# Averaging weights loaded first, weight preparation on GpSimd, wider spreading tiles and later folds in a fused normalise-and-convolve kernel

## The edit

It does these things:
- **Start.** The averaging weights (256 columns of the constants) are loaded by a DMA of their own with its own semaphore; the first `sum_ref` waits for them and the first strip of x only. The other constants and a ready-made `tapsel` come in two more DMAs. The total of half 0 moves from ScalarE to VectorE (`first_total`); ScalarE's totals now also wait for the count of those before. `stt` and `stw` are made on GpSimd (`projections`), behind the first fold. `zbias` is taken behind the maxima.
- **rouse.** Eight matmuls whose result is overwritten run on TensorE between the second reference and the first gates.
- **GpSimd's fold** in the odd half stands behind the second addition of quarters.
- **sum_ref** in the even half stands in the third group's place, behind `spread`; its copy on VectorE and the wait for it move along.
- **spread** on 32x128 tiles: 12 matmuls for 48, with the four column shifts of the selector side by side.
- **Second bank set.** In the last half, group 1 of `conv_c` goes to `ab_ps`; the groups' waits are one addition less there.

```diff
+            def projections():
+                flat = stw[:].rearrange("p k m -> p (k m)")
+                nc.gpsimd.tensor_tensor(stt[:], mask_t, bk.to_broadcast([P, 96]), ALU.mult).then_inc(t_masked, 1)
+                nc.gpsimd.tensor_tensor(flat, mask_s, wk.to_broadcast([P, 96]), ALU.mult).then_inc(s_masked, 1)
+                pool.wait_ge(t_masked, 1)
+                pool.wait_ge(s_masked, 1)
+                nc.gpsimd.tensor_tensor(flat, flat, stt[:], ALU.add).then_inc(stw_ready, 1)
...
-            pool.wait_ge(w_loaded, 64)
+            pool.wait_ge(w_loaded, 80)
             fold_weights(0)
+            projections()
...
                 if ahead:
                     sum_quarter(t + AHEAD, 1)
+                    sum_quarter(t + AHEAD, 2)
                 if k == 1 and n + 1 < N:
                     fold_weights(n + 1)
                 if ahead:
-                    sum_quarter(t + AHEAD, 2)
                     sum_quarter(t + AHEAD, 3)
...
-            nc.scalar.dma_start(const_sb[:], const_d).then_inc(w_loaded, 16)
+            nc.scalar.dma_start(const_sb[:, 0:SEL], const_d[:, 0:SEL]).then_inc(avg_loaded, 16)
             nc.scalar.dma_start(vec_sb[:], vec_d).then_inc(w_loaded, 16)
             nc.scalar.dma_start(wf_sb[:], wf_d).then_inc(w_loaded, 16)
             nc.scalar.dma_start(w1_sb[:], w1_d).then_inc(w_loaded, 16)
+            nc.scalar.dma_start(const_sb[:, SEL:NCONST], const_d[:, SEL:NCONST]).then_inc(w_loaded, 16)
+            nc.scalar.dma_start(tapsel[:], tapsel_d).then_inc(w_loaded, 16)
...
             def total(h):
                 early = h < EARLY
+                wait(act, totalled, h)
...
             for h in range(HALVES):
                 square(h, 0)
                 square(h, 1)
-                total(h)
+            total(1)
...
+            def first_total():
+                dve.wait_ge(summed, 2)
+                nc.vector.tensor_reduce(stats[:, 0, 0:1], sums[0][:], AX.X, ALU.add).then_inc(totalled, 1)
...
-            weights()
             take_ref(0)
             for h in range(HALVES):
                 for j in range(3):
                     strip_maximum(h, j)
             pool_maxima(0)
+            first_total()
+            take_zbias()
             take_stats(0)
...
+            def rouse():
+                for u in range(2):
+                    for q in range(CHUNKS):
+                        last = nc.tensor.matmul(ab_ps[q * CM:(q + 1) * CM, u, 0:5 * WID], w1_sb[:, 0:CM],
+                                                x_sb[:, 0, 0:5 * WID], start=True, stop=True)
+                last.then_inc(roused, 1)
+                pe.wait_ge(roused, 1)
...
-                        for q in range(CHUNKS):
-                            last = nc.tensor.matmul(ab_ps[32 * q:32 * q + 32, c, 0:TPIX].rearrange(
-                                                        "p (r w) -> p r w", w=WID),
-                                                    sel[rows, q, kw, :], s_sb[rows, :, kw:kw + WID],
-                                                    start=(kw == 0), stop=(kw == 2))
+                        last = nc.tensor.matmul(ab_ps[:, c, 0:TPIX].rearrange("p (r w) -> p r w", w=WID),
+                                                sel[rows, kw, :], s_sb[rows, :, kw:kw + WID],
+                                                start=(kw == 0), stop=(kw == 2))
...
             def conv_c(h, g):
+                to = c_banks(h, g)
...
-                    last = nc.tensor.matmul(c_ps[:, q, 0:GPIX], tapw[rows, :],
+                    last = nc.tensor.matmul(to[:, q, 0:GPIX], tapw[rows, :],
...
-                wait(pe, c_added, GROUPS * (t - 1) + 1)
+                if ab:
+                    wait(pe, c_added, GROUPS * (t - 1) + 1)
                 if k == 1 and n + 1 < N:
                     pe.wait_ge(mean_ready, n + 2)
-                if k == 0 and n + 2 < N:
-                    sum_ref(n + 2)
                 if c:
                     conv_c(t - 1, 1)
                 if ab:
                     spread(t)
-                wait(pe, c_added, GROUPS * (t - 1) + 2)
+                wait(pe, c_added, GROUPS * (t - 1) + (2 if ab else 1))
...
+                if k == 0 and n + 2 < N:
+                    sum_ref(n + 2)
                 if k == 0 and n < N:
                     sum_tapw(n)
```

More of the change, by code:

```diff
@@ L118, in conv_kernel @@
         f_zeroed = sem("f_zeroed")
+        avg_loaded = sem("avg_loaded")
         w_loaded = sem("w_loaded")
-        masked = sem("masked")
+        s_masked = sem("s_masked")
+        t_masked = sem("t_masked")
         stw_ready = sem("stw_ready")
-        tapsel_init = sem("tapsel_init")
         zb_summed = sem("zb_summed")
@@ L182, in group, with c_banks @@
             return half(h).rearrange("p (q w) -> p q w", q=CHUNKS)[:, :, g * GPIX:(g + 1) * GPIX]
+        def c_banks(h, g):
+            return ab_ps if h == STEPS - 1 and g == 1 else c_ps
         def stored(h):
@@ L418, in add @@
                 part = group(h, g)
-                nc.vector.scalar_tensor_tensor(part, c_ps[:, :, 0:GPIX], zbias[:], part, ALU.add,
+                nc.vector.scalar_tensor_tensor(part, c_banks(h, g)[:, :, 0:GPIX], zbias[:], part, ALU.add,
                                                ALU.add).then_inc(c_added, 1)
-            weights()
             take_ref(0)
@@ L538, in sum_tapw @@
                                  ).then_inc(tapw_summed, 1)
-            pe.wait_ge(w_loaded, 64)
+            pe.wait_ge(avg_loaded, 16)
+            sum_ref(0)
+            pe.wait_ge(w_loaded, 80)
+            pe.wait_ge(ref_ready, 1)
             nc.tensor.matmul(zb_ps, wf_sb[:], vec_sb[0:CM, 3:4], start=True, stop=True
@@ L548, in _ @@
             sum_ref(1)
+            rouse()
             pe.wait_ge(ref_ready, 2)
@@ L561, in _ @@
                     pe.wait_ge(tapsel_ready, n + 1)
+                if k == 1 and n + 2 < N:
+                    pe.wait_ge(ref_ready, n + 3)
                 if k == 1 and n + 1 < N:
@@ L577, in _ @@
                     spread(t)
-                wait(pe, c_added, GROUPS * (t - 1) + 2)
-                if k == 0 and n + 2 < N:
-                    pe.wait_ge(ref_ready, n + 3)
+                wait(pe, c_added, GROUPS * (t - 1) + (2 if ab else 1))
                 if k == 1 and n + 1 < N:
                     sum_gates(n + 1)
+                if k == 0 and n + 2 < N:
+                    sum_ref(n + 2)
                 if k == 0 and n < N:
@@ L587, in _, with box_taps @@
                     conv_c(t - 1, 2)
+def box_taps():
+    out = np.zeros((CM, CHUNKS, 32), np.float32)
+    out[:, :, BOX] = 1.0
+    return out.reshape(CM, CHUNKS * 32)
 def constants():
@@ L599, in constants @@
             for kw in range(3):
-                sel[:, 8 * kh + 2 * q, q, kw, 3 * kh + kw] = 1.0
-                sel[:, 8 * kh + 2 * q + 1, q, kw, BOX] = 1.0
+                sel[:, 8 * kh + 2 * q, kw, q, 3 * kh + kw] = 1.0
+                sel[:, 8 * kh + 2 * q + 1, kw, q, BOX] = 1.0
     out[:, SEL:SEL + 384] = sel.reshape(P, 384)
     for q in range(CHUNKS):
-        out[0:CM, SELT + 32 * q + BOX] = 1.0
         for kh in range(3):
@@ L627 @@
         "const_in": constants(),
+        "tapsel_in": box_taps(),
     }
```

25 lines of the change are left out of this document (8 added, 17 removed).

## The computation

```python
def _gn(v, G=32, eps=1e-5):                 # 32 groups of 4 channels
    ...
f = relu(conv1x1(x, w1, b1))                # 128 -> 32 channels
pooled = x.reshape(N, C, 3, 32, 3, 32).max(axis=(3, 5))
g = relu(conv1x1(pooled, w1, b1))
W_dyn = wk * g + bk                         # [n, ., 32, 3, 3], one filter per image
y = conv3x3(f, W_dyn) + b_adap              # one group per image
return x + conv1x1(y, w_fuse, b_fuse)       # x here: the input; above: _gn(input)
```

## Baseline

| | |
|---|---|
| runs | median 801.64 us (800.58 to 802.25, 3 runs) |
| profiled execution | 803.64 us; span from first to last instruction 801.8 us |
| busy: PE, DVE, ACT, POOL | 651.1, 684.6, 571.8, 580.0 us (81, 85, 71, 72%) |
| transfers | 304 MB, 379 GB/s over the span |
| mean granted TensorE clock | 0.954 of full speed |
| chain that ended last | DMA 28%, DVE 19%, PE 19%, POOL 16% |

### One profiled run, no edit

The page is one execution under the profiler, slowest core; times in us unless marked ns, Lnnn a source line. Parts: engine busy times, 40 slices in busy tenths (PEclk is TensorE's granted clock), DMA queues, the critical chain, the costliest instruction groups (busy, mean ns, idle before and its releaser), DMA issues.

```text
span 801.8 us, 25099 instructions
## 1 busy us (share of the span) xinstructions
PE 651.1 (81%) x11138; PEld 293.2 (37%) x11138; DVE 684.6 (85%) x582; ACT 571.8 (71%) x706; POOL 580.0 (72%) x545
## 2 busy tenths in 40 slices
PE   0388888898788889888878888889878878988894
PEld 0133333343333334333333433334433433433341
DVE  3658889999898998898999978898989989899954
ACT  2887777778777777877777777777887767688630
POOL 5466897787789777788877758877868886687700
PEclk9998999999999999999999979999999999999996
DMA  9944999999999999999999989999999999999557
GB/s 370 429 177 208 397 406 387 399 412 411 405 409 406 393 403 397 404 410 411 415 406 395 403 348 409 394 387 403 421 405 410 398 418 374 391 406 420 221 243 275
DMA packets 21036, 304.24 MB, mean 379 GB/s; under 512 B 2337, under 2 KB 4033, under 8 KB 4929
## 3 DMA queue, kind: packets, MB, share of 16 engines
q1 hardware_dynamic: 20448, 302.00, 91.8%
q10 hardware_dynamic: 480, 0.64, 0.2%
HBM read 151.64 MB, written 150.99 MB: 377 GB/s over the span
## 4 chain that ended last, share of the span: by engine, by line
DMA 28%; DVE 19%; PE 19%; POOL 16%; issue 8%; ACT 5%; SPq 1%; POOLq 0%; DVEq 0%; ACTq 0%
DMA x_sb<-x_in 28%; DVE x_sb L419 13%; POOL sums L243 11%; PE c_ps L513 6%; PE ab_ps L489 5%; DVE strip_max L381 5%; ACT f_sb L323 3%; PE ab_ps L480 3%; PE ab_ps L501 3%; PE c_ps L520 2%; POOL sm L260 1%; DVE tapw L412 1%; ACT fields L334 1%; POOL w_fold L267 1%; ACT sums L314 1%
## 5 line engine op out<-in xcount | busy, mean ns | idle before, releaser
L419 DVE SCALAR_TENSOR_TENSOR x_sb<-c_ps,zbias,x_sb 128x1536 f32<-128x1536 f32 x192 | 346.5, 1805 | 13.6 <-PE c_ps L513 13.6
L381 DVE TENSOR_REDUCE strip_max<-x_sb 128x3 f32<-128x1536 f32 x192 | 333.3, 1739 | 0.0
L243 POOL TENSOR_TENSOR sums<-sums,x_sb 128x1152 f32<-128x1152 f32 x120 | 317.2, 2643 | 7.1
L306 ACT ACTIVATE squares<-x_sb,ref 128x2304 bf16<-128x2304 f32 x128 | 283.0, 2211 | 13.0 <-DVE ref L392 10.9
L513 PE MATMUL c_ps<-fields,tapw 32*128 32x384 f32 x1536 | 190.7, 545 | 24.9 <-DVE x_sb L419 22.8
L480 PE MATMUL ab_ps<-x_sb,w_fold 128*32 128x480 f32 (+2 forms) x1536 | 164.6, 545 | 10.0 <-ACT fields L334 7.4
L489 PE MATMUL ab_ps<-f_sb,stw 128*32 128x294 f32 x1536 | 123.8, 461 | 54.2 <-ACT f_sb L323 54.2
L243 POOL TENSOR_TENSOR sums<-x_sb 128x1152 f32<-128x1152 f32 x60 | 158.5, 2642 | 0.0
L501 PE MATMUL ab_ps<-s_sb,const_sb 32*32 32x288 f32 x6144 | 151.8, 423 | 2.1 <-issue 1.7
L314 ACT ACTIVATE sums<-sums 128x1152 f32<-128x1152 f32 (+1 forms) x64 | 78.0, 1219 | 81.5 <-POOL sums L243 81.5
L334 ACT ACTIVATE fields<-ab_ps 128x1152 f32<-128x1152 f32 x64 | 72.4, 1132 | 86.2 <-PE ab_ps L501 86.2
(11 more groups left out here) (42 smaller groups left out, 261.0 us busy)
## 6 DMA issues: line engine op xcount, KB each, us to landing
x_out<-x_sb SPq DMA_DIRECT2D x63, 2304.0 KB, 10.0
x_sb<-x_in SPq DMA_DIRECT2D x62, 2304.0 KB, 15.9
x_sb<-x_in SPq DMA_DIRECT2D x6, 768.0 KB, 9.8
x_out<-x_sb SPq DMA_DIRECT2D x3, 768.0 KB, 4.7
const_sb<-const_in ACTq DMA_DIRECT2D x1, 545.5 KB, 6.0
w_sb<-w_in ACTq DMA_DIRECT2D x1, 64.0 KB, 9.3
vec_sb<-vec_in ACTq DMA_DIRECT2D x1, 2.5 KB, 7.5
wf_sb<-wf_in ACTq DMA_DIRECT2D x1, 16.0 KB, 7.7
```

The costliest lines, as they stand in the source:

```text
L243: nc.gpsimd.tensor_tensor(to, quarter(h, 0) if j == 1 else to, quarter(h, j), ALU.add).then_inc(summed, 1)
L306: nc.scalar.activation(squares[:], half(h)[:, j * QPIX:(j + 1) * QPIX], ACT.Square, bias=ref[:, m % NX:m % NX + 1], scale=-1.0, accum_out= ...
L381: nc.vector.tensor_reduce(strip_max[:, p, :], blocks, AX.XY, ALU.max).then_inc(maxed, 1)
L419: nc.vector.scalar_tensor_tensor(part, c_ps[:, :, 0:GPIX], zbias[:], part, ALU.add, ALU.add).then_inc(c_added, 1)
```

## Timing with the edit

The kernel now needs 4.7% less time.

The changed kernel takes 765.46 us (median of 4 runs, 758.85 to 769.53), the kernel before 801.94 in the same runs: a ratio of 0.9527, with a 95% interval of 0.9446 to 0.9607. The profiled execution took 769.53 us, its span is 767.7, so it is the slowest of the four. The four lie 10.7 us apart; a difference of 1 or 2 us between two single traces therefore says little.

The account below looks back on a forecast made before the run. It took the middle as bound by landing loads at 23.23 us per image and, in stretches, GpSimd's sums at 23.72. 803.64 -9.0 -14.9 -3.2 -1.4 -0.6 = 774.5; the runs' median 2.0 lower: 772.5 us, range 766 to 780.

Parts of the forecast that it names:

- The start: Up to the first load behind a store (load 8): issued 9.0 us earlier, bounds 6.5 and 10.5.
- The rousing matmuls: At the start, ahead of the first convolution on TensorE: a gain of 1.0 us, bounds 0 and 1.9.
- Store 0 to store 1: At the start: 14.1 us between these stores, 3.3 us less with GpSimd's fold later, bounds 2.5 and 4.
- Fold later, reference later, in the middle: In the middle: pace from 23.75 to 23.2 us per image over 27 images, 14.9 us less, bounds 0 and 23.
- Where DMA is full this buys a deeper queue, not pace: In the middle: moving the reference to the third group shortens its loop from 6.9 to 3.7 us without improving pace.
- nothing in the trace but the fold's wait makes the slower chain: In the middle: only GpSimd's wait behind the fold makes the 23.72 us chain; argued against an unchanged pace.
- a pace under 22.8: In the middle: a sign that would show the prediction wrong, against its pace of 23.2 us per image.
- The reference at the last landing, spreading and banks: At the end: 3.2 us less for the later reference, 1.4 for spreading, 0.6 for second banks.
- What was to show it: Signs throughout: statistics at 23 to 25 us, load 8 at 65 to 69, DMA share 0.99 or more, 404 to 412 GB/s.
- The middle keeps its pace: Rival, in the middle: images stay at 23.75 us, the 14.9 us are not gained, 787.4 us; chance 0.20.
- the slower clock: Rival, in the middle: TensorE falls to half clock behind its long wait; 851 us at a quarter of the work; chance 0.07.
- DMA gives more: Rival, in the middle: the deeper queue lets pace fall to VectorE's 21.9 us per image, 737 us; chance 0.07.

Follow-up runs that it names:

- a_fold: The kernel before with one part of the change alone, GpSimd's fold moved behind the second quarter; 801.81 us, ratio to before 0.9973.
- u_ref: The changed kernel with the reference matmul, its copy and its wait back in the second group of the even half; 785.32 us.
- u_start: The changed kernel with the old order of the start and no rousing matmuls, but still six weight loads; 774.07 us.
- u_bank: The changed kernel without the second bank set and with the old waits in the last two steps; 767.42 us.
- u_spread: The changed kernel with spreading back on 32x32 tiles, 96 instructions for 24; 766.63 us.
- g_noref: The changed kernel with images 2 to 31 reusing the first two images' references, so no reference matmul or its load wait in the loop; 755.26 us.
- d_copy: The changed kernel's SyncE loads and stores alone, all computation left out, output a copy of the input; 709.53 us, one run.

## Looking back

### Why the prediction came out as it did

The total was near (772.5 for 765.46), half a microsecond outside the forecast's own range of 766 to 780 and inside the wider one from 762. But one of its steps was wrong, and the term that rested on it was too small; an end that gave less than taken hid part of that.

**What bounds the kernel: read too simply.** The prediction saw two chains, 23.23 and 23.72 us per image, and took the first, through a landing load, for what the transfers can do and the second, through GpSimd's sums, for the stall. a_fold's chain and the share of 0.70 in u_ref show that the first was a stall too: a loop of load, reference, spreading, store, load, in which the transfers run dry.

**The start: right in size, -9.6 for -9.0, partly by luck.** Statistics at 23.19, just ahead of the 23.4 to 24.6. The rousing matmuls gave 1.7 us at the convolution (4.02 to 2.29), near their upper bound; weight preparation cost 0.5 as taken (convolution 1.78 us behind the fold's last multiplication at 27.23, before 1.32). Store 0 came 5.9 us earlier, though these three sum to 7.2 (5.9-0.5+1.7, rounded). The other 1.3 went at half 1: its convolution starts 7.2 us earlier (39.81 for 46.98), but behind TensorE's wait of 2.85 us for ScalarE it ran at half clock (0.50 from 39.8 to 45 us; before, 0.85 from 44 to 50) and took 4.06 us for 2.92, its output matmuls 1.33 for 1.19. So what rousing brings on balance is not shown. Store 0 to store 1 fell from 14.1 to 10.4, a little more than the 3.3 taken. Three parts a little better than taken and one loss that was not foreseen make the sum. u_start shows that what the start loses reaches the end.

**Fold later, reference later, in the middle: the step that failed.** "Where DMA is full this buys a deeper queue, not pace" is wrong, and so is "nothing in the trace but the fold's wait makes the slower chain". The fold alone gave no pace; the reference alone gave 0.33 us per image, and both 0.86. Undone in the changed kernel, the reference costs 0.64 per image and the fold 0.10 (0.25 by the ratios). The table of loops says why: each edit shortens one loop and is worth what the other loop then allows. The term, -14.9, became -22.7. Counted as the prediction counted, from landing to landing over 27 images, it is -21.8 (23.66 to 22.86 per image): load 8 of the kernel before lands at 90.2, not at about 88, so its pace was not 23.75 and the term should have been smaller still. Two things made it too small. The pace of 23.2 was that of a loop that the change itself was about to shorten; and its lower bound, 22.9 from a rate of 412, took a rate for a limit that was an average over pauses: 406 GB/s at a share of 0.99 of the earlier trace rows were read off a queue with 2.2 transfers in it. By the prediction's own words a pace under 22.8 would be wrong, and it is 22.77.

**The reference at the last landing, spreading and banks: -1.8 for -5.2.** After's profiled end, 75.4 us, is longer than those of u_bank and u_spread, 73.2 and 73.1, so a single trace tells this sum only to some 2 us; by the others it is about -4. In the prediction's own cut, from half 62's landing to the end, before has 72.7 us, u_ref 71.8 and after 69.1: -3.6 in all, and 2.7 for the later reference, which was taken at 3.2. Of the other parts, the banks' 0.6 is 0.2, for the reason given, transfers in the way. Spreading came out at 1.63 us for the predicted 1.7. By the speedups in the Trainium skill (TensorE: Matmul & The Clock Gate, Part 3) the prediction's estimate was 0.86 of the old time; measured are 0.71, and the measurement decides. That its time counts nothing in the middle held for the changed kernel (u_spread); with either loop in place it counted 0.36 and 0.39 us per image.

**What was to show it.** Held: statistics, load 8 at 66.2, spreading, share 1.00. In part: GpSimd's wait for the means is 2.0 us on average (62.5 over 32) but up to 7.0; ScalarE's wait for the sums is down to 25.3 us, at most 0.9 at a time, but not gone. Missed: the rate is above 404 to 412; the reference waits for a load in 15 images only, GpSimd's first quarter in 25; the last addition is some 6 us ahead of the transfers' end (in before some 3), not 2, so the additions were further from setting the end than thought.

**The rivals.** "The middle keeps its pace" and the slower clock did not come: the granted clock is 0.95 over the middle. The half clock behind TensorE's waits is there, 0.50 over 4 us in the row above, where the transfers cover it. "DMA gives more" was nearer than its chance of 0.07 said: after went a third of the way from 23.2 to 21.9, and g_noref, with VectorE as its bound, two thirds.

**Left open.** Whether 431 GB/s without computation against 425 with it (g_noref, 100 to 650 us) is the engines' own traffic or only the queue; nothing here separates the two. Nor was it tried whether the room for eight halves holds the transfers back: SyncE's loads wait for a landing store 56.5 us in after and 208.0 us, 52 times, in g_noref.

### What to carry to other kernels

A chain of waits that passes through a landing transfer is not yet a transfer limit: follow it on to what issued that transfer, and if it comes back to itself, price every instruction in the loop, for each can cost time until another loop binds (spreading, 0.66 us shorter at full clock, gave 0.36 to 0.39 per image). Two loops of nearly the same length hide each other, so one edit alone may give nothing and its partner then all; test them singly and together before crediting either. A transfer share near 1.00 is no ceiling either: take the ceiling from a run that only copies.

### What the hardware showed that was not expected

The share reads 1.00 or 1.01 at 415, 425 and 431 GB/s alike (after, g_noref, d_copy). What goes along with the rate is the number of transfers in flight: 2.2 with 401 to 404 GB/s, 2.6 with 415, 2.9 with 425, 3.44 with 431, and over the whole table the pace falls as they rise, but for differences of 0.1 us. The pace stands in both numbers, so part of this is arithmetic; that more transfers in flight cause the rate is not shown.

At the start the granted clock reads 1.00 (before to 40 us, u_start to 42, after to 39), also where the convolution takes 4.02 us (before) or 4.07 (u_start) instead of 2.29 (after). There only the durations show that TensorE is slow. Behind a wait later on the reading agrees with them, as at half 1 of after, 0.50.
